# Three engines' orders in a step of a graph-attention kernel: the score split, the division, the exp of z and a head's sum change places

**Trace summary.** How to read it: one execution, slowest core, us unless ns; L and a number is a source line. 1 busy time by engine, 2 the same in 40 slices (tenths; PEclk the granted TensorE clock), 3 DMA queues, 4 the chain that set the end, 5 groups by cost and what they waited for, 6 DMA issues and landing times.

```text
span 360.8 us, 8305 instructions; the slowest of 8 cores (357.0 to 360.8 us)
## 1 busy us (share of the span) xinstructions
PE 297.9 (83%) x3206; PEld 224.5 (62%) x3206; DVE 286.0 (79%) x724; ACT 219.5 (61%) x405; POOL 197.0 (55%) x170
## 2 busy tenths in 40 slices
PE   5878989797988889989897987998989898985550
PEld 4646767586757567876565665776767676763440
DVE  0734989798887797777967687797979797979996
ACT  2465777872637767775577455588686868684202
POOL 4338768889511650320204209397949494949761
PEclk9999999998989999999999999999999999998555
DMA  7495040010100000000000000000000000000002
GB/s 162 119 259 167 4 117 18 13 55 6 62 2 2 1 3 2 2 0 2 3 2 1 2 0 2 3 0 2 2 3 1 3 2 0 2 35 12 29 16 87
DMA packets 9270, 10.81 MB, mean 30 GB/s; under 512 B 2954, under 2 KB 9104, under 8 KB 9232
## 3 DMA queue, kind: packets, MB, share of 16 engines
q1 hardware_dynamic: 8128, 8.72, 8.5%
q10 hardware_dynamic: 1104, 1.57, 1.7%
HBM read 8.72 MB, written 1.57 MB: 29 GB/s over the span
## 4 chain that ended last, share of the span: by engine, by line
PE 32%; DVE 21%; ACT 17%; issue 15%; POOL 12%; DMA 2%; POOLq 0%; DVEq 0%; SPq 0%; ACTq 0%
DVE buf_a L1560 7%; PE ps_h L867 4%; POOL buf_d L1977 4%; POOL buf_b L2026 3%; PE ps_t L264 3%; POOL buf_b L2019 3%; PE ps_t L725 3%; PE ps_h L749 2%; PE ps_b L927 2%; ACT passed L310 2%; PE ps_o L790 2%; DMA x<-in_x 2%; DVE probsT L1683 2%; PE ps_h L256 2%; PE ps_o L780 2%
## 5 line engine op out<-in xcount | busy, mean ns | idle before, releaser
L1560 DVE SCALAR_TENSOR_TENSOR buf_a<-ps_b,minus_d,maskT 128x256 f16<-128x256 f32 x288 | 118.8, 471 | 3.8 <-PE ps_b L763 3.3
L790 PE MATMUL ps_o<-buf_b,buf_a 128*128 128x66 f16 x1152 | 59.0, 198 | 8.7 <-DVE buf_a L1560 7.6
L790 PEld LDWEIGHTS ps_o<-buf_b,buf_a 128*128 128x128 f16 x1152 | 52.3, 100 | 17.2 <-DVE buf_a L1560 11.3
L328 POOL TENSOR_TENSOR rstd<-var_eps,minus_half 128x2 f32<-128x2 f32 x15 | 10.7, 716 | 68.8 <-DVE var_eps L323 54.5
L551 POOL TENSOR_TENSOR w_lo<-w_stage,w_hi 128x384 f16<-128x384 f32 x24 | 24.1, 1032 | 20.9 <-ACT w_stage L542 20.9
L256 PE MATMUL ps_h<-w_hi,x_hi 128*128 128x384 f16 x96 | 31.8, 332 | 3.6 <-DVE x_lo L1530 2.4
L257 PE MATMUL ps_h<-w_lo,x_hi 128*128 128x384 f16 x96 | 31.7, 330 | 0.0
L258 PE MATMUL ps_h<-w_hi,x_lo 128*128 128x384 f16 x96 | 31.7, 330 | 0.0
L763 PE MATMUL ps_b<-s_parts,pick 128*128 128x256 f16 x144 | 28.1, 278 | 1.8 <-DVE buf_a L1560 1.8
L1977 POOL TENSOR_TENSOR buf_d<-buf_d,x_plus 128x768 f32<-128x768 f32 x11 | 19.9, 1809 | 16.0 <-DVE buf_d L1599 16.0
L780 PE MATMUL ps_o<-buf_b,neg_adj 128*128 128x198 f16 x192 | 23.1, 267 | 6.0 <-POOL buf_b L2026 3.1
(11 more groups left out here) (163 smaller groups left out, 831.5 us busy)
## 6 DMA issues: line engine op xcount, KB each, us to landing
out_x<-x SPq DMA_DIRECT2D x8, 192.0 KB, 1.9
x<-in_x SPq DMA_DIRECT2D x3, 384.0 KB, 6.8
w_stage<-in_L_gnn_W SPq DMA_DIRECT2D x2, 576.0 KB, 3.9
w_stage<-in_L_gnn_H_w SPq DMA_DIRECT2D x2, 576.0 KB, 4.0
w_stage<-in_L_gnn_W ACTq DMA_DIRECT2D x3, 192.0 KB, 6.5
w_stage<-in_L_gnn_H_w ACTq DMA_DIRECT2D x1, 576.0 KB, 10.2
w_stage<-in_L_gnn_Wq SPq DMA_DIRECT2D x1, 576.0 KB, 5.0
w_stage<-in_L_gnn_Wk SPq DMA_DIRECT2D x1, 576.0 KB, 9.0
```

Of the source, the lines that this page charges most:

```text
L790: last = nc.tensor.matmul(sums[:, t, h % HALF].rearrange("p r e -> p (r e)"), w_att[:, h % NW, m, t * P:(t + 1) * P], vals[g.p][:, r, m, h ...
L1560: last = nc.vector.scalar_tensor_tensor(w_att[:, h % NW, m], ps_b[:, h // 2 % 2, h % 2 * N:(h % 2 + 1) * N], minus_d[:, g.p, m, h:h + 1], ...
```

**Timings so far.**

- time, median of 3 runs: 362.77 us (361.33 to 363.05)
- profiled execution: 362.56 us; span of the slowest core 360.8 us
- PE / DVE / ACT / POOL busy: 83% / 79% / 61% / 55% of the span
- chain that ended last: PE 32%, DVE 21%, ACT 17%, issue 15%, POOL 12%
- weights, a 128x256 tile (L1560, DVE): x288, 471 ns each
- gate, a 128x384 matmul (L749, PE): 326 ns each, overlapping

**Task.**

```python
def gat(x, adj, W, b, w_src, w_dst, H_w, H_b):            # 12 heads of 32 channels, 256 nodes, 384 channels
    h = einsum('bnd,ade->bane', x, W); th = tanh(h)
    attn = th @ w_src + swapaxes(th @ w_dst, 2, 3)
    attn = where(attn >= 0, attn, 0.2 * attn)
    attn = softmax(where(~adj, -999.0, attn))
    feat = elu(merge_heads(attn @ h + b))
    gate = sigmoid(x @ H_w.T + H_b)
    return gate * feat + (1 - gate) * x
x = layernorm(x + gat(x, ...))                             # layers 0, 2, 3; layer 1: masked attention
```

**Patch.** TensorE: sum_head of head 5 behind two parts of the next graph's gate. ScalarE: exp_z behind exp_gd and normalise_apply, gate_scale behind split_hi. VectorE: gat_divide ahead of heads 3; split_sd and place_max ahead of add_eps and heads 4; elu behind heads 6 and the first weigh_half; split_lo ahead of heads 7.

```diff
 # TensorE, gat_step
                     sum_head(g, 4)
-                    sum_head(g, 5)
                     if exists(n):
                         gate_part(n, 1, 0)
                         gate_part(n, 1, 1)
+                    sum_head(g, 5)
                     broadcast_pair(g, 4)
 # ScalarE, gat_step
                     if done:
                         squares_on_scalar(older)
-                    if is_gat(b):
-                        exp_z(b)
                     if exists(n):
                         exp_gd(n)
                     if exists(b) and is_att(b):
                         normalise_apply(b)
                     elif is_gat(b) and is_gat(older):
                         normalise_apply(older)
-                    if exists(n):
-                        gate_scale(g)
+                    if is_gat(b):
+                        exp_z(b)
                     if not exists(n):
                         exp_end(0)
                         exp_end(1)
                     if exists(ahead):
                         split_hi(ahead)
                     if exists(n):
+                        gate_scale(g)
                         gate_tanh(n)
                         keep_vals_hi(n)
 # VectorE, gat_step
                     if is_gat(b):
                         invert_sums(b)
+                        gat_divide(b)
                     weights(g, 3)
-                    if is_gat(b):
-                        gat_divide(b)
...
                     if exists(n):
                         max_targets(n)
+                        split_sd(n)
+                        place_max(n)
                     if done:
                         add_eps(done)
                     weights(g, 4)
-                    if exists(n):
-                        split_sd(n)
-                        place_max(n)
                     if done:
                         normalise_shift(done)
                     weights(g, 5)
+                    weights(g, 6)
+                    weigh_half(g, 0)
                     if is_gat(b):
                         elu(b)
-                    weigh_half(g, 0)
-                    weights(g, 6)
-                    weights(g, 7)
                     if exists(ahead):
                         split_lo(ahead)
+                    weights(g, 7)
                     weights(g, 8)
```

**Effect.** Run time went up by 1.4%.

The changed kernel takes 367.33 us (median of 4 runs, 366.92 to 367.75) against 362.35 us for the kernel before: ratio 1.014, 95% interval 1.011 to 1.0169. It is slower by 5.0 us.

A forecast was written before the change was run, and what follows sets the result against it. It took a loop through GpSimd, ScalarE, TensorE and VectorE to pace middle steps, and VectorE to bound the last. 0.5 + 1.5 + 2.4, less about 0.5, gave 362.8 + 3.9, rounded to 366.5 us, range 361.5 to 369.0.

The forecast's parts named there:

- An ordinary step gains nothing: Ordinary middle steps: GpSimd's scale_values starts about 1 us earlier but elu_difference waits for the late elu; +0.1 us a step.
- the 0.5 us charged for five of them: Ordinary middle steps: the forecast's sum for five to six of them, 0.5 us added in all.
- The strongest way to the other side: Six ordinary steps: elu in time, 0.96 us kept each, about 359.5 us; chance of faster by over 0.5%: 0.12.
- The last step loses 2.4 us: Last step, bounded by VectorE: elu waits for exp of z, now behind normalise_apply, until about 342.7; 2.4 us lost.
- The two steps that have no layer norm to finish: Two steps without squares to wait for: elu becomes the later input, costing about 0.5 to 1 us each, 1.5 together.
- The credit of 0.5 us: Near the end: VectorE's idle time before add_eps is filled, taking about 0.5 us off the predicted loss.

**Why the prediction was right, and where a step missed.**

The measured outcome is +5.0 us (362.35 to 367.33), and its main cause is operations put behind others whose inputs come late, in steps that had no slack for it. Exp of z alone, put back ahead of normalise_apply in the last step, took the kernel from 367.33 to 364.70 us. With gate_scale, elu and exp of z put back in three early steps as well it took 361.52 us, although the ordinary steps kept every new order.

- *An ordinary step gains nothing, although the scores are ready 1 us earlier, because GpSimd's elu_difference then waits for the late elu; +0.1 us a step.* Right in mechanism, as far as the ordinary steps go: scale_values came 1.16 us earlier after add_eps, GpSimd idled 1.48 us, and the step measured 18.00 instead of 18.03 us, so the 0.5 us charged for five of them was not there. The early split alone made steps of 17.24 us and 359.24 us in all; with the elu moved behind heads 6 and weigh_half as well it was 17.95 and 362.95 us. The late sum of head 5, which the prediction counted in, was not needed for that.
- *The strongest way to the other side: the elu comes in time, about 0.96 us a step is kept, 359.5 us in all.* The condition did not hold in the change. With the elu left in place, 0.79 us was kept in each of the last three ordinary steps and 0.3 to 0.6 in the two before, 359.24 us in all.
- *The last step loses 2.4 us, since exp of z stands behind normalise_apply.* The elu waited 2.20 us, and with exp of z alone put back in that step the stretch fell by 2.29 us and the kernel to 364.70 us. Against the kernel before the stretch grew by 1.6 us on most cores: there the kernel before had lost 0.7 us, where VectorE's division took 4.09 us instead of about 1.03. VectorE's order in the last step is the same in both kernels, and the division also took 1.03 us with the early split and the late elu alone; what changed is the moment at which it met GpSimd's operations. The credit of 0.5 us, given for filled idle time on VectorE, is near that size but had this other source, which is luck.
- *The two steps that have no layer norm to finish, and so no squares to wait for, lose 0.5 to 1 us each, 1.5 together, because the elu comes late.* The cause was right, the term too small: they lost 1.41 us in layer 0 and 0.91 in layer 2, 2.3 in all; putting elu and exp of z back returned 1.14 and 0.87. Exp of z was done 1.2 us before the elu there, so the elu's place is what cost.
- *Missed altogether: gate_scale behind split_hi.* The forecast had no term for it. In layer 0's first step ScalarE has no slack: it goes on to split weights and then takes the tanh that the next step waits for. Before, gate_scale's 0.84 us ran in the wait for TensorE's transposes. From its scale_values to the next one the time grew by 0.99 us, and 0.93 came back in the run that put back gate_scale there, and elu and exp of z in later steps.

So the direction and the main waits were foreseen, and that the total of 366.5 us came within 0.8 us of 367.33 is in part luck. The missing 1.0 us and the 0.8 by which the early steps were too small stood against two charges that did not fall due: the 0.5 for ordinary steps, and 0.3 of the last step (2.4 less the credit of 0.5, where 1.6 was measured); and the kernel before, taken at 362.8, measured 362.35.

**What to carry to other kernels.**

On engines that take their operations in program order, as here, an operation moved back costs what the operations now ahead of it wait for, not only what they take: look for the step where the one ahead waits longest, often the first or the last, and keep the old order there. When one input of a join comes earlier, read off the slack of the other inputs first; here the early split was worth 0.9% alone and nothing with the elu moved behind 1.9 us of other work. Price a reorder in each kind of step: here five middle steps came out neutral, and four others lost 4.8 us.

**What the runs showed of the hardware.**

VectorE and GpSimd operations on SBUF tiles, running at the same time, stretched each other well beyond their own durations. The timeline of the kernel before, at the division of the last step:

```profile
332.62 1.85 POOL L1991 TENSOR_TENSOR y<-buf_d,x 128x768 f32<-128x768 f32 x1
...
332.95 4.09 DVE L1593 TENSOR_TENSOR buf_d<-buf_e,rden 128x768 f32<-128x768 f32 x1
334.42 1.81 POOL L2105 TENSOR_TENSOR att_flat<-att_flat,buf_c 128x768 f32<-128x768 f32 x1
336.31 2.40 POOL L2107 TENSOR_TENSOR att_flat<-x,att_flat 128x768 f32<-128x768 f32 x1
```

The same division in the kernel after:

```profile
336.01 1.04 DVE L1592 TENSOR_TENSOR buf_d<-buf_e,rden 128x768 f32<-128x768 f32 x1
...
336.18 2.58 POOL L1988 TENSOR_TENSOR y<-buf_d,x 128x768 f32<-128x768 f32 x1
```

The division issued at 332.95, in the middle of one GpSimd operation, and ended at 337.04, about 0.8 us after the next one had ended; in the kernel after it took 1.04 us, and there it was GpSimd's addition that took longer (2.58 us where 1.83 is usual). With the early split alone the elu came first and GpSimd's multiplication took 2.23 us instead of 1.48. The Trainium skill, page "SBUF — State Buffer", section "SBUF: two separate sides", says that the two engines share a port pair which one of them holds for a whole instruction while the other blocks, and that a VectorE operation with two SBUF inputs takes part in that against a GpSimd operation that reads SBUF. By that rule each of these operations takes its own time and the rest of the other's. The trace agrees nearly: estimated from the rows, the multiplication comes to 1.48 + 0.89 = 2.37 us (2.23 measured) and GpSimd's addition to 1.83 + 0.87 = 2.70 (2.58). The division reads as having waited longer than one operation: its own 1.03, the 1.52 left of the first operation and 1.76 of the next make 4.31 us, and 4.09 were measured. On two cores it waited through the first alone and took 2.32. What decides between the two is not shown; in both cases the division had started 0.32 to 0.36 us into GpSimd's operation.

The same collision goes with a spread between cores. In the kernel before, the stretch into the last step was 16.95 to 16.97 us on the six cores whose division took 4.09 or 4.10 us, and 16.26 or 16.27 on the two where it took 2.32. With the early split alone it was 16.99 us on the one core whose division took 3.91, and 16.27 to 16.29 on the seven where it took 2.12 to 2.14.
